# Graph attention on eight cores: a third score bank, zero-tile products in the load phase, moved projections and tail, and reciprocals turned once and spread by transfers

## The chip, the cores and the metric

The kernel runs on all eight cores of one Trainium2 chip. Each core takes two of the sixteen graphs and all of the weights; the cores exchange nothing. The metric is device time in microseconds (us) of the slowest core. The engines of a core are named PE (TensorE, matrix products), PEld (its weight loads), DVE (VectorE), ACT (ScalarE), POOL (GpSimd) and SP (SyncE, which here only issues transfers, one after the other).

## What is computed

For each graph, with x of 512 nodes by 256 features, an adjacency matrix of 512 by 512, and four weights of 256 by 256:

```python
q = heads(x @ Wq); k = heads(x @ Wk); v = heads(x @ Wv)       # 8 heads of 32
scores = einsum('bhnd,bhmd->bhnm', q, k) / sqrt(32)
scores = where(adj, scores, -inf)
attn = softmax(scores, axis=-1)
out = einsum('bhnm,bhmd->bhnd', attn, v)                     # heads side by side: n x 256
y = layernorm(x + relu(out) @ Wo)                            # over the 256 features, no scale, eps 1e-5
```

All of it is float32.

## The kernel before

A core does its two graphs (b = 0, 1) one after the other. A graph has 32 steps: a step s is one tile of 128 nodes against all 512 nodes, for one head. The eight heads stand in two groups g of four; steps 0 to 15 are group 0, steps 16 to 31 group 1. Every engine has a program written out by hand in this order of steps, and semaphores tie the engines together; the position of every piece of work is an `if s == ...` in the loop of its engine.

One step runs through four stages. PE makes the scores in a bank of PSUM (`sc_ps`, L291; one product over 96 rows, because q and k are split into a high and a low float32r part and three combinations are stacked by transfers, L233). DVE adds the mask and takes the row's minimum (L681, `mask_and_min`). ACT takes the exponential with that minimum as bias and sums the row (L576, `exp`; the sum goes to `den`). PE turns the 128 x 512 result in four transposes (L300, `turn`) into one of two banks of `tr_ps`, and ACT (even steps, L586) or DVE (odd steps, L696) copies it to `probs_t`. PE's loop gives out the scores of step s + 3 (AHEAD) ahead of the turn of step s. With two score banks, the scores of step s + 3 wait until DVE has masked step s + 1. DVE copies the turned step s - 3 in its even step s; ACT copies s - 2.

Around these steps stand, on PE: the projections of q and k (L306 for graph 1, L317 to L321 for graph 0 with waits between the parts), of v (L331), the product of the turned probabilities with v (`attend`, L353, half a group at a call), the output projection (L399), and `spread_rden` (L344): for each of the 16 row sums' reciprocals of a group one product with the identity, which spreads a column of `rden` over 32 partitions and 128 columns. ACT copies the spread reciprocals to `rden_t` (L611), and DVE multiplies the rectified attention output with them (`relu`, L731). `av_ps` has two banks, one for each group; q1 and k1 of graph 0, two of the spreads and some output tiles borrow them.

Before the first scores, PE does eight products of a zero tile (`warm`, L427), then the projections of q and k for group 0, chunk by chunk of the contraction as x and the weights land, then q1, the first two scores, k1 and the third scores. ACT makes the high parts, DVE the low parts (L599, L706). Graph 1's last group is finished in three parts by nodes (PARTS: tiles 0 and 1, tile 2, tile 3): `spread_part` (L391), `attend_part` (L376), `relu_part` (L738), `project_out_tile` (L417 to L421), then residual, statistics and normalisation tile by tile (L767, L774, L781, L783, L951 on POOL for the reciprocal root, L788), with the variance taken in three goes (NORMS).

SP's queue in order: loads of x, weights and adjacency; stacking of group 0, x of graph 1, stacking of group 1; the residual x and the adjacency of graph 1; the two stackings of graph 1 (12 transfers each); the second residual x; the output of graph 0; the four output tiles of graph 1, each when it is normalised.

## Time and profile before

| | before |
|---|---|
| median of 3 runs (lowest to highest) | 112.83 us (112.53 to 113.15) |
| the profiled execution's own time | 113.01 us |
| span of its slowest core (core 6) | 110.8 us |
| spans of the eight cores | 108.1 to 110.8 us |
| DVE busy | 82.9 us (75%) |
| ACT busy | 75.1 us (68%) |
| POOL busy | 30.7 us (28%) |
| PE busy | 101.2 us (91%) |
| DMA, mean over the span | 111 GB/s |

The profile is of one execution and of the slowest core. Its times start with that core's first instruction; the execution's own time is 2.2 us above the span. PE's busy time overlaps itself, since products are pipelined and their ends are modelled, so the start of the next product tells more than the length of one.

### The profile page before, as it was taken

The page shows a single profiled execution, that of the slowest core. Times are in us where ns is not written, and L with a number is a line of the kernel's source. Part 1 is how long each engine was busy: PE and PEld are TensorE (multiplying, and loading weights), DVE is VectorE, ACT ScalarE, POOL GpSimd, SP SyncE. Part 2 cuts the span into 40 slices and gives each one's busy share as a digit, 9 for nine tenths or more (in the row PEclk, how much of TensorE's full clock was granted, in tenths as well). Part 3 has the DMA queues.
Part 4 walks back from the last instruction along what each step waited for, and adds up shares of the span by engine and source line. Part 5 has one row for each costly group of instructions (what it writes and reads, how often), then busy time and mean ns, then how long its engine had stood idle before and what let it go on. Part 6 is the DMA issues. An engine that isn't in the chain of part 4 may idle for free.

```text
span 110.8 us, 2337 instructions; the slowest of 8 cores (108.1 to 110.8 us)
## 1 busy us (share of the span) xinstructions
PE 101.2 (91%) x798; PEld 71.4 (64%) x798; DVE 82.9 (75%) x220; ACT 75.1 (68%) x182; POOL 30.7 (28%) x36
## 2 busy tenths in 40 slices
PE   5949999999999999999998999989999999989920
PEld 2325766799788876539995384759965486657810
DVE  0415579997979996468999671998999779576862
ACT  4223246899999899377999966689967868590000
POOL 2000460199000072405185000060000006992420
PEclk9996799999999999999999999999999999999995
DMA  3579478994899389400058820000005000003222
GB/s 61 136 234 328 177 187 202 259 216 116 198 235 327 93 203 206 104 4 0 0 121 203 201 48 0 3 0 6 0 0 189 6 3 0 0 0 126 70 95 95
DMA packets 9082, 12.33 MB, mean 111 GB/s; under 512 B 1072, under 2 KB 4656, under 8 KB 9072
## 3 DMA queue, kind: packets, MB, share of 16 engines
q1 hardware_dynamic: 9072, 12.19, 41.5%
q8 instruction: 6, 0.10, 0.5%
q14 instruction: 4, 0.03, 0.1%
HBM read 5.24 MB, written 1.05 MB: 57 GB/s over the span
## 4 chain that ended last, share of the span: by engine, by line
PE 59%; DVE 9%; issue 6%; ACT 5%; DVEq 1%; POOLq 1%; POOL 1%
PE tr_ps L300 18%; PE sc_ps L291 11%; PE av_ps L353 10%; PE work_ps L331 5%; PE work_ps L306 5%; DVE probs L681 3%; ACT probs L576 3%; PE av_ps L376 3%; PE work_ps L399 3%; DVE probs_t L696 2%; ACT probs_t L586 2%; PE work_ps L344 2%; DVE relu_t L731 1%; PE av_ps L344 1%; DVE row_min L681 1%
## 5 line engine op out<-in xcount | busy, mean ns | idle before, releaser
L576 ACT ACTIVATE probs<-probs,row_min 128x512 f32<-128x512 f32 x64 | 46.3, 725 | 12.0 <-DVE row_min L681 11.8
L681 DVE CUSTOM_DVE_ANT_0 probs<-sc_ps,mask 128x512 f32<-128x512 f32 x64 | 43.3, 684 | 13.8 <-PE sc_ps L291 11.5
L300 PE MATMUL tr_ps<-ident,probs 128*128 128x128 f32 x256 | 39.2, 275 | 1.5 <-DVE probs_t L696 0.4
L300 PEld LDWEIGHTS tr_ps<-ident,probs 128*128 128x128 f32 x256 | 30.9, 140 | 9.3 <-DVE probs_t L696 3.4
L291 PE MATMUL sc_ps<-stacks 96*128 96x512 f32 x60 | 27.5, 459 | 0.6 <-DVE row_min L681 0.5
L696 DVE COPY probs_t<-tr_ps 128x512 f32<-128x512 f32 x32 | 22.0, 686 | 0.0
L586 ACT COPY probs_t<-tr_ps 128x512 f32<-128x512 f32 x32 | 18.4, 575 | 4.0 <-PE tr_ps L300 3.4
L291 PEld LDWEIGHTS sc_ps<-stacks 96*128 96x128 f32 x60 | 11.3, 188 | 8.5 <-issue 4.8
L902 POOL TENSOR_SCALAR mask<-adj_in 128x512 bf16<-128x512 int32 x4 | 7.7, 1930 | 22.4 <-DVE row_min L681 22.4
L576 ACT ACTIVATION_READ_ACCUMULATOR probs<-probs,row_min 128x1 f32 x64 | 12.2, 191 | 0.0
L353 PE MATMUL av_ps<-probs_t,v_sb 128*32 128x512 f32 x96 | 11.5, 595 | 0.0
L917 POOL CAST xt_hi<-relu_t 128x512 fp32r<-128x512 f32 x3 | 1.8, 612 | 30.5 <-DVE relu_t L731 30.4
L599 ACT CAST qk_parts<-work_ps 128x512 fp32r<-128x512 f32 x6 | 3.5, 586 | 2.8 <-PE work_ps L321 2.3
L353 PEld LDWEIGHTS av_ps<-probs_t,v_sb 128*32 128x32 f32 x96 | 2.7, 109 | 4.1 <-issue 4.1
L681 DVE DVE_READ_ACCUMULATOR2_ANT row_min<- 128x1 f32 x64 | 5.3, 83 | 0.0
L331 PE MATMUL work_ps<-w_hi,xt_hi 128*128 128x256 f32 x16 | 5.2, 323 | 0.0
L706 DVE TENSOR_TENSOR qk_parts<-work_ps,qk_parts 128x512 fp32r<-128x512 f32 x6 | 4.1, 687 | 1.4 <-ACT qk_parts L599 1.4
L947 POOL TENSOR_SCALAR w_in<-v_sb,mean_var,rstd 128x256 f32<-128x256 f32 x4 | 4.9, 1226 | 0.2 <-POOL rstd L944 0.2
L892 POOL CAST w_hi<-w_in 128x512 fp32r<-128x512 f32 (+1 forms) x3 | 1.6, 542 | 11.4 <-DMA w_in<-in_L_gnn_Wk 10.1
L427 PE MATMUL sc_ps<-warm 128*128 128x512 bf16 x8 | 3.6, 631 | 1.2 <-DVE warm L803 1.2
L331 PE MATMUL work_ps<-w_lo,xt_hi 128*128 128x256 f32 x16 | 4.5, 281 | 0.0
L331 PE MATMUL work_ps<-w_hi,xt_lo 128*128 128x256 f32 x16 | 4.5, 281 | 0.0
(119 smaller groups left out, 130.4 us busy)
## 6 DMA issues: line engine op xcount, KB each, us to landing
stacks<-qk_parts SPq DMA_DIRECT2D x45, 128.0 KB, 2.4
xt_in<-in_x_t SPq DMA_DIRECT2D x4, 256.0 KB, 3.0
adj_in<-in_adj SPq DMA_DIRECT2D x4, 256.0 KB, 8.0
x_res<-in_x SPq DMA_DIRECT2D x2, 512.0 KB, 4.0
adj_in<-in_adj SPq DMA_DIRECT2D x1, 1024.0 KB, 7.9
out<-w_in SPq DMA_DIRECT2D x1, 512.0 KB, 3.8
out<-adj_in SPq DMA_DIRECT2D x4, 128.0 KB, 1.7
w_in<-in_L_gnn_Wq SPq DMA_DIRECT2D x2, 128.0 KB, 4.8
```

Source lines behind the costliest of these rows:

```text
L291: pe.matmul(sc_ps[:, s % 2, :], stacks[:, 0, HG * g + h, cols(t)], stacks[:, 1, HG * g + h, :], start=True, stop=True).then_inc(s_scored, 1)
L300: last = pe.transpose(tr_ps[:, s % 2, cols(m)], probs[:, s % SLOTS, cols(m)], ident[:])
L306: last = pe.matmul(dst, wp[:, which, c, cols(g)], xp[:, b, c, :], start=(c == 0 and n == 0), stop=(c == DT - 1 and n == 2))
L331: last = pe.matmul(work_ps[:, bank, i * D:(i + 1) * D], xp[:, b, c, cols(t)], wp[:, 2, c, :], start=(n == 0), stop=(n == 3 * DT - 1))
L353: last = pe.matmul(av_ps[h * DK:(h + 1) * DK, g, :], v_sb[:, b, m, c0:c0 + DK], probs_t[g][:, h, m, :], start=(m == 0), stop=(m == NT - 1))
L576: act.activation(probs[:, s % SLOTS, :], probs[:, s % SLOTS, :], ACT.Exp, bias=row_min[:, s:s + 1], scale=-1.0, accum_out=den[:, g, HG * t ...
L586: act.copy(probs_t[g][:, h, :, cols(t)], tr_ps[:, s % 2, :].rearrange("p (m n) -> p m n", m=NT)).then_inc(s_copied_a, 1)
L681: start_met(dve.tensor_tensor_reduce(probs[:, s % SLOTS, :], sc_ps[:, s % 2, :], mask[:, t, :], 1.0, 3.0e38, ALU.add, ALU.min, row_min[:, ...
L696: dve.tensor_copy(probs_t[g][:, h, :, cols(t)], tr_ps[:, s % 2, :].rearrange("p (m n) -> p m n", m=NT)).then_inc(s_copied_v, 1)
L706: dve.tensor_tensor(qk_parts[:, g, LOW[which], :], src, qk_parts[:, g, HIGH[which], :].bitcast(F32), ALU.subtract).then_inc(s_qklo, 1)
L902: start_met(pool.tensor_scalar(mask[:, t, :], adj_in[:, t, :], 0.0, NEG_EDGE, ALU.is_equal, ALU.mult)).then_inc(s_mask, 1)
L947: start_met(pool.tensor_scalar(out_sb[:, t, :], z[:, t, :], mean_var[0][:, t, 0:1], rstd[0][:, t:t + 1], ALU.subtract, ALU.mult)).then_inc ...
```

## The change

The diff has five parts; all of them only move, add or replace instructions. What is computed stays the same.

1. **Three score banks.** `BANKS = 3`, and `sc_ps` has three banks; `av_ps` has one instead of two. The scores of step s + 3 now wait for the mask of step s. The second attention product into `av_ps` must wait for the `relu` of the one before.
2. **Reciprocals.** For the three whole groups, `spread_rden` on PE becomes `turn_rden`, one transpose of the 128 x 16 reciprocals into 16 rows; ACT copies 16 x 128 to `rden_rows`; SP issues four transfers, each from 4 rows to 128 partitions (each row read 32 times), and `relu` waits for those. The parts of the last group keep `spread_part`.
3. **Start.** Two zero-tile products stand after the first chunk of q0, three after the first chunk of k0 (`keep_busy`). q1 is split round the first scores, k1 goes behind them. q0's high and low parts are made for the first tile of 128 columns ahead of the rest; DVE instead of ACT makes the high part of x's second chunk.
4. **Placement.** Projections of v and of graph 1's q and k are spread over other steps; the two halves of `attend` for groups (0,0) and (0,1) now stand together (steps 23 and 1).
5. **Tail.** `relu(1,0)`, the inverses of the parts, statistics and output tiles are in new places, the variance is taken in two goes, step 31 is copied by ACT, and the last output tile's transfer is issued by ACT.

```diff
+    BANKS = 3
-    NORMS = ((0, 1), (1, 2), (2, 4))
+    NORMS = ((0, 2), (2, 4))
+        rden_rows = sb("rden_rows", [GS, NG, P])
-        sc_ps = psum("sc_ps", [P, 2, N])
+        sc_ps = psum("sc_ps", [P, BANKS, N])
-        av_ps = psum("av_ps", [P, NG, N])
+        av_ps = psum("av_ps", [P, N])
+        def bank(b, s):
+            return (STEPS * b + s) % BANKS
...
+            def spread_rden(n, g):                      # on SP
+                sp.wait_ge(s_rden, n + 1)
+                for t in range(NT):
+                    rows = rden_rows[t * HG:(t + 1) * HG, g, :].unsqueeze(1).broadcast_to([HG, DK, P])
+                    sp.dma_start(rden_t[:, g, cols(t)], rows).then_inc(s_rdt[g], 16)
...
             stack(1, 0)
+            spread_rden(0, 0)
             stack(1, 1)
+            spread_rden(1, 1)
             sp.wait_ge(s_z, 2)
             sp.dma_start(x_res[:], x_d[1]).then_inc(s_xres, 16)
+            spread_rden(2, 0)
...
-                if b or s >= 2:
-                    pe.wait_ge(s_masked, STEPS * b + s - 1)
+                if b or s >= BANKS:
+                    pe.wait_ge(s_masked, STEPS * b + s + 1 - BANKS)
...
-                for t in range(NT):
-                    for h in range(HG):
-                        s = t * HG + h
-                        last = pe.matmul(dst[h * DK:(h + 1) * DK, cols(t)],
-                                         rden[:, g, s:s + 1].broadcast_to([P, DK]), ident[:],
-                                         start=True, stop=True)
-                last.then_inc(s_spread, 1)
+                dst = rows_bank(b, g)
+                pe.transpose(dst[:GS, :P], rden[:, g, :], ident[:]).then_inc(s_spread, 1)
...
+            def keep_busy(n):
+                for _ in range(n):
+                    pe.matmul(sc_ps[:, 0, :], warm[:, :P], warm[:], start=True, stop=True)
-            for c in range(DT):
-                project_qk_first(0, 0, work_ps[:, 1, :], (c,))
-                project_qk_first(1, 0, work_ps[:, 0, :], (c,))
-            project_qk_first(0, 1, av_ps[:, 0, :])
+            project_qk_first(0, 0, work_ps[:, 1, :], (0,))
+            keep_busy(2)
+            project_qk_first(1, 0, work_ps[:, 0, :], (0,))
+            keep_busy(3)
+            project_qk_first(0, 0, work_ps[:, 1, :], (1,))
+            project_qk_first(1, 0, work_ps[:, 0, :], (1,))
+            project_qk_first(0, 1, av_ps[:], (0,))
             pe.wait_ge(s_const, 3)
             scores(0, 0)
             scores(0, 1)
-            project_qk_first(1, 1, av_ps[:, 1, :])
             scores(0, 2)
...
-                        if s == 20:
+                        if s == 23:
                             copied(0, GS)
-                            pe.wait_ge(s_qklo, 4)
-                            spread_rden(0, 0)
+                            pe.wait_ge(s_qklo, 7)
+                            turn_rden(0, 0)
                             attend(0, 0, (0, 1))
                         if s == 23:
                             attend(0, 0, (2, 3))
...
-                        if s == 3:
+                        if s == 1:
                             copied(1, 0)
-                            pe.wait_ge(s_rden, 1)
+                            pe.wait_ge(s_relu, 1)
                             attend(0, 1, (0, 1))
-                        if s == 6:
+                        if s == 1:
                             pe.wait_ge(s_vc, 3)
-                            spread_rden(0, 1)
+                            turn_rden(0, 1)
                             attend(0, 1, (2, 3))
...
-                        if s == 24:
+                        if s == 28:
                             pe.wait_ge(s_z, 2)
                             spread_part(0)
-                        if s == 26:
                             attend_part(0)
                         if s == 30:
                             spread_part(1)
+                            attend_part(1)
+                        if s == 29:
                             project_out_tile(0)
                         if s == 31:
-                            attend_part(1)
-            project_out_tile(1)
+                            project_out_tile(1)
+                        if s == 31:
+                            project_out_tile(2)
+                        if s == 31:
+                            project_out_base(3)
             spread_part(2)
             attend_part(2)
-            project_out_tile(2)
-            project_out_tile(3)
+            project_out_last(3)
```

The output projections of graph 0 stand at steps 10, 13, 15 and 17 of graph 1 (before: 12, 13, 15, 16), the halves of graph 1's q and k at steps 9, 11, 13, 15, 15, 17, 18 and 21 of graph 0 (before: 9 to 12 and 14 to 17), and the v products at 3, 4, 6, 8, 26, 27, 29 and 31 (before: 2, 3, 5, 6, 25, 26, 28, 29). On DVE, `relu(0,0)` goes from step 29 to 30, `relu(0,1)` from 11 to 9, `relu(1,0)` from 26 to 29, the residual sums to step 22, the statistics to 25, and the inverses of parts 0 and 1 from steps 23 and 28 to 31.

## Rows read from the trace of the kernel before

**Rows 1.** The spans of cores 0 and 6, and their mean granted TensorE clock.
```profile
core 0: 109.6 us, clock 1.000
core 6: 110.8 us, clock 0.972
```

**Rows 2.** All waits: engine and line, releaser: total us, times, longest.
```profile
DVE probs L681 <- PE sc_ps L291: 11.5, 10, 2.4
```

**Rows 3.** The chain that ended last, core 6: start us, us, what.
```profile
21.61 0.24 PE sc_ps L291
...
22.43 0.71 PE work_ps L331 x6
...
23.38 0.44 PE tr_ps L300 x4
...
29.02 0.70 PE work_ps L306 x3
...
42.46 1.01 PE av_ps L344 x32
43.47 1.72 PE av_ps L353 x16
...
82.69 1.85 PE av_ps L353 x16
...
88.81 0.44 PE sc_ps L291
```

**Rows 4.** Timeline of the start, core 6: start, us, instruction, [idle <- releaser].
```profile
10.45 0.63 PE L319 MATMUL work_ps<-xt_hi,w_lo 128*128 128x512 f32 x1
14.49 0.69 DVE L681 CUSTOM_DVE_ANT_0 probs<-sc_ps,mask 128x512 f32<-128x512 f32 x1 [1.30 <-PE sc_ps L285]
15.11 1.26 DVE L687 TENSOR_SCALAR mask<-adj_in 128x512 bf16<-128x512 int32 x1
```

**Rows 5.** Stretches of core 6: length, busy us of each engine, PEclk, DMA share, GB/s.
```profile
6.00:8.00 2.00, 0.47 (x2) 0.19 (x1) 0.42 (x1) 0.41 (x1) 0.00 (x0) 1.00 0.81 257
10.00:12.00 2.00, 2.00 (x6) 1.58 (x5) 0.77 (x2) 1.05 (x2) 0.40 (x1) 0.50 0.94 342
```

**Rows 6.** Timeline of core 0 in the same phase.
```profile
10.14 0.39 PE L319 MATMUL work_ps<-xt_hi,w_lo 128*128 128x512 f32 x1
```

**Rows 7.** Timeline of core 6 behind an attention product.
```profile
45.80 0.69 DVE L681 CUSTOM_DVE_ANT_0 probs<-sc_ps,mask 128x512 f32<-128x512 f32 x1 [2.32 <-PE sc_ps L291]
46.41 0.69 DVE L696 COPY probs_t<-tr_ps 128x512 f32<-128x512 f32 x1
47.16 0.66 PE L300 MATMUL tr_ps<-ident,probs 128*128 128x128 f32 x4
...
59.80 0.50 PE L291 MATMUL sc_ps<-stacks 96*128 96x512 f32 x1
```

**Rows 8.** Timeline of SP: the first stacking of graph 1 (start, us, issues).
```profile
36.75 9.14 SPq L233 DMA_DIRECT2D stacks<-qk_parts  x12
```

**Rows 9.** Transfers, whole span: size, issue to landing.
```profile
stacks<-qk_parts SPq DMA_DIRECT2D x45, 128.0 KB, 2.4
```

**Rows 10.** Queue in 37:45 (stacks), then 104:111 (outputs): packets, MB, share of 16 engines.
```profile
q1 hardware_dynamic: 799, 1.31, 71.9%
...
q1 hardware_dynamic: 576, 0.52, 22.2%
```

**Rows 11.** Timeline of the tail, core 6.
```profile
93.52 1.93 PE L376 MATMUL av_ps<-probs_t,v_sb 128*32 128x256 f32 x32
100.49 1.08 PE L376 MATMUL av_ps<-probs_t,v_sb 128*32 128x128 f32 x32
101.50 0.38 PE L419 MATMUL work_ps<-w_hi,xt_hi 128*128 128x256 f32 x1
101.96 0.59 PE L421 MATMUL work_ps<-w_in,relu_t 128*128 128x256 f32 x2
106.03 0.43 DVE L774 BATCH_NORM_STATS2 stats<-tr_ps 128x6 f32<-128x256 f32 x1
```

More of the change, by code:

```diff
@@ L135, in build @@
         s_rden = sem("s_rden")
+        s_rdt = [sem(f"s_rdt{g}") for g in range(NG)]
         s_relu = sem("s_relu")
@@ L191, in av_part @@
         def av_part(p):
-            return (av_ps[:, LAST_G] if p < 2 else sc_ps[:, 1])[:, nodes(p)]
+            return (av_ps[:] if p < 2 else sc_ps[:, bank(1, STEPS - 1)])[:, nodes(p)]
         def part_of(t):
@@ L282, in scores @@
                     for n, (qp, kp) in enumerate(((HIGH[0], HIGH[1]), (LOW[0], HIGH[1]), (HIGH[0], LOW[1]))):
-                        if s == 0:
-                            pe.wait_ge((s_qkhi, s_qklo, s_qklo)[n], (2, 1, 2)[n])
-                        last = pe.matmul(sc_ps[:, s % 2, :], qk_parts[rows, 0, qp, cols(t)],
+                        if s == 0 and n == 0:
+                            pe.wait_ge(s_qkhi, 1)
+                            pe.wait_ge(s_q0hi, 1)
+                        if s == 0 and n == 1:
+                            pe.wait_ge(s_q0lo, 1)
+                        if s == 0 and n == 2:
+                            pe.wait_ge(s_qklo, 1)
+                        if s == 1 and n < 2:
+                            pe.wait_ge((s_qkhi, s_qklo)[n], 2)
+                        last = pe.matmul(sc_ps[:, bank(b, s), :], qk_parts[rows, 0, qp, cols(t)],
                                          qk_parts[rows, 0, kp, :], start=(n == 0), stop=(n == 2))
@@ L290, in scores @@
                     pe.wait_ge(s_stack[g][h], STACKED * (b + (0 if g == 0 and h == 0 else 1)))
-                pe.matmul(sc_ps[:, s % 2, :], stacks[:, 0, HG * g + h, cols(t)],
+                pe.matmul(sc_ps[:, bank(b, s), :], stacks[:, 0, HG * g + h, cols(t)],
                           stacks[:, 1, HG * g + h, :], start=True, stop=True).then_inc(s_scored, 1)
@@ L335, in project_v, with turn_rden @@
                     last.then_inc(s_v, 1)
[L337 removed]
+            def turn_rden(b, g):
                 pe.wait_ge(s_recip, 2 * b + g + 1)
[L340 to L347 removed]
+                dst = rows_bank(b, g)
+                pe.transpose(dst[:GS, :P], rden[:, g, :], ident[:]).then_inc(s_spread, 1)
             def attend(b, g, ms):
@@ L358, in copied @@
             def copied(b, s):
-                pe.wait_ge(s_copied_a, STEPS // 2 * b + s // 2)
-                pe.wait_ge(s_copied_v, STEPS // 2 * b + s // 2)
+                every = b == 1 and s == STEPS
+                pe.wait_ge(s_copied_a, STEPS // 2 * b + s // 2 + (1 if every else 0))
+                pe.wait_ge(s_copied_v, STEPS // 2 * b + s // 2 - (1 if every else 0))
             def attend_part(p, ms=range(NT)):
@@ L610, in copy_rden @@
                 act.wait_ge(s_spread, 2 * b + g + 1)
-                act.copy(rden_t[:, g, :], spread_bank(b, g)).then_inc(s_rden, 1)
+                act.copy(rden_rows[:, g, :], rows_bank(b, g)[:GS, :P]).then_inc(s_rden, 1)
             def copy_part_rden(p):
@@ L681, in mask_and_min @@
                 start_met(dve.tensor_tensor_reduce(
-                    probs[:, s % SLOTS, :], sc_ps[:, s % 2, :], mask[:, t, :], 1.0, 3.0e38,
+                    probs[:, s % SLOTS, :], sc_ps[:, bank(b, s), :], mask[:, t, :], 1.0, 3.0e38,
                     ALU.add, ALU.min, row_min[:, s:s + 1])).then_inc(s_masked, 1)
```

229 lines of the change are left out of this document (132 added, 97 removed).

## The prediction

> **What bounds the kernel now.** I read the list of cores first. Core 6 is the slowest at 110.8 us with a mean clock of 0.972, core 0 needs 109.6 us at 1.000 [rows 1]: about 1.2 us of the slowest core is a stretch at a lower clock. The stretches place it: in 6 to 8 us PE is busy 0.47 us, and in 10 to 12 us its granted clock is 0.50, the 1.2 GHz level [rows 5]. A projection product takes 0.63 us there and 0.39 us on core 0 at full clock [rows 4, 6].
>
> The waits name one big pair that touches the path: DVE's mask waits for scores, 11.5 us in ten waits [rows 2]. The chain of waits says where this counts. It runs through PE in repeating pieces: a turn 0.44, scores 0.23, half a v projection 0.71, half a q or k projection 0.70, half an attention product 1.72 to 1.85, a spread of reciprocals 1.01 [rows 3]. A plain step costs PE 0.67 us. DVE needs 0.61 for a mask and 0.61 for a copy in every second step, so 0.91 a step [rows 7]. So where an extra stands in each step PE is the limit, and where none stands DVE is, and PE waits. I cut the span at three points of the chain: the end of graph 0's step 9 with its projection (29.02 + 0.70 = 29.7) [rows 3], the end of the turn of graph 1's step 1 (59.8, the next scores) [rows 7], and the start of attention (1,0) (82.7) [rows 3]. The four parts last 29.7, 30.1, 22.9 and 28.1 us.
>
> **Part 1, the start (before 29.7).** Products of zero tiles fill most of the 1.5 us hole before k0, so I take the clock to stay at its upper level. q0 and k0 end then 0.7 us earlier than on core 6: three products of the second k0 chunk at some 0.2 us less each. The scores no longer wait for all of q1 (0.7 us) but only for its first chunk, and the first low part needs 128 columns instead of 512. I work out the first mask at 13.2 against 14.49 [rows 4], a gain of 1.3. Another 1.0 comes behind it. Before, the next 5 us are DVE's: a mask of the adjacency that took 1.26 us [rows 4] and two low parts stand in steps 0 to 3. These low parts move to steps 3 and 7, where PE has extras and DVE has slack. PE's work itself is unchanged (q1's second chunk and k1 only come later). Bounds: 0.4 (clock falls anyway, DVE stays the limit) to 3.0. I take 2.3, which puts step 9's end at 27.4.
>
> **Part 2, graph 0 to step 1 of graph 1.** PE's list is the same but for one spread: 24 steps at 0.67 = 16.1, seven halves of q and k at 0.70 = 4.9, four halves of v = 2.8, two halves of attention = 3.6, and 1.01 for the spread, together 28.4 of the 30.1 measured; 1.7 was idle. The transpose of 16 columns costs one piece of a turn, 0.11, so 0.9 goes. New is a wait at step 23: `turn_rden` needs graph 1's seventh low part, which DVE makes in its step 25, behind a high part on ACT. From the scores of step 25 on I get 0.8 us in which PE stands, with attention and all later scores queued behind it. Against that, 0.5 of the old idle time lay at places where now projections stand, and 0.5 more where a third bank lets scores go out before the previous mask is done. After: 28.9, a gain of 1.2 (bounds 0.2 and 2.2).
>
> **Part 3, to attention (1,0).** Before 22.9: 18 steps 12.1, attention 3.6, spread 1.0, four output products at 0.71, 19.5 in all, and 3.4 idle. After, attention (0,1) stands in one block of 3.7 us at step 1. Behind an attention product the first mask starts 0.68 us after the first scores, and DVE had idled 2.32 us [rows 7, 2]. A third bank gives DVE one mask (0.61) more of stock in the block, yet the block is twice as long, so DVE starves once for some 2 us instead of twice for 1.5 to 2.5. Then nine steps without extras follow: DVE masks steps 5 to 9 with two copies and `relu(0,1)` (8 x 0.61), and step 10's turn starts some 2.0 us after its mask (copy, then turn 0.75 behind it [rows 7]); this makes 8.0 us where PE's nine steps need 6.0. So 2.0 us idle there and 0.4 elsewhere, 18.6 + 2.4 = 21.0. I take 21.3, a gain of 1.6 (bounds 0.5 and 2.5).
>
> **Part 4, attention (1,0) to the end.** Before, it is 23.3 us to the last tile's statistics at 106.03 [rows 11] and 4.8 behind them. After: half of attention 1.85, three steps 2.0 and 0.3 for the first scores behind it, transpose and second half 1.85: 6.0 to point E, at step 22 (before, this point lay at 88.81 with step 22 still to come [rows 3]). From E, DVE does ten pieces at 0.61 in order: mask 26 (starting 0.68 after E), copy, masks 27 and 28, copy, mask 29, `relu(1,0)`, mask 30, copy, mask 31; then means 0.4 and the inverse 0.2: E + 7.4. PE has done six steps by E + 5.1 and its `spread_part(0)` waits for that inverse, with turns 29 to 31 behind it: 2.3 us lost. Then PE runs 0.5 + 1.86 (attention of part 0, [rows 3, 11] have 1.93 busy) + three turns 1.3 + spreads 0.7 + attention of parts 1 and 2 at 1.0 each + four output tiles at 0.9 to 1.0 ([rows 11]: 101.50 to 102.5), with 0.7 of relu on the way: last product at E + 18.1, statistics at E + 18.7, as `relu_part(2)` and two normalisations stand ahead of them. 6.0 + 18.7 = 24.7 against 23.3. The last two output transfers are issued from two queues, which I put at 0.2; two variance rounds instead of three change nothing on the path, as the last round was already of two tiles. Part 4 loses 1.2 (bounds: a loss of 3.0, a gain of 0.7 without PE's wait).
>
> **The transfers of reciprocals.** They add twelve issues to SP. The stackings of graph 1 take 9.14 us for twelve issues [rows 8], 0.76 each, and one lands 2.4 after its issue [rows 9]. SP reaches the first spread at about 45.5, behind the stacking, and needs 4 x 0.6 to issue (my estimate, since a stack's 0.76 holds back-pressure of its 128 KB); relu(0,0) wants it at 50.9. The second waits behind the next 12 stacks, to 59.6, and is wanted at 64.8. The third goes out after the 512 KB load of the residual x, 1 us before E, and is wanted at E + 4.3. At 0.6 x 3 + 2.4 = 4.2 each lands in time with 0.4 to 1.2 us to spare. None of this kind is in the trace. From below it costs nothing; the top is rival C. As the margins are slim and each late one stalls DVE with masks queued behind it and PE behind these, I take 1.0 in all.
>
> **Sum.** 2.3 + 1.2 + 1.6 - 1.2 - 1.0 = 2.9. The profiled execution took 113.0, so 110.1 after it; the median of before lies 0.2 below the profiled one: **109.9 us**, own range 108.3 to 111.3.
>
> **Rivals.**
> A, nothing is late: the landings hide wholly and half of PE's wait at `spread_part(0)` goes, since DVE is ahead. For it: DVE has idle time before that point. Against it: ten pieces of DVE are counted out of the order of the code. 109.9 - 1.0 - 1.1 = 107.8.
> D, the zero tiles don't do what they are for: the granted clock still falls between the loads, as in [rows 5]. For it: k0 comes late on core 6 and some 1 us of hole stays. 109.9 + 1.2 = 111.1.
> B, the gain is waited away: the blocks of 3.7 us starve DVE at step 23 too (0.9), and all DVE-bound stretches in graph 1 grow to their bound (1.1), with 0.6 more in the tail: 112.5.
> C, the other side: each spread transfer reads only 4 rows of SBUF, and is worked off by 4 of the 16 DMA engines. It writes 128 packets of 512 bytes, so four transfers are 512 packets, 128 on each of four engines. A packet took 43 ns with outputs of 1 KB (0.222 x 7 x 16 us / 576) and 115 ns with stacks of mostly 2 KB (0.719 x 8 x 16 / 799) [rows 10]. At 43 ns this is 5.5 us instead of 1.4, and the landings come 7.5 us after the first issue: the first relu is 2.1 late, the second 0.2 more, the third 2.7 with the residual's packets ahead. 5.0 in place of my 1.0 gives 113.9; at 115 ns the four take 14.7 us, and the first and third relu each come some 9 us later still: over 125. It decides from about 40 ns a packet on; at 25 ns it costs 1 to 2. For it: the source has four partitions, which none of the transfers in the trace has. Against it: a 512-byte packet should be shorter than a 1 KB one.
> The Trainium skill (DMA: Bandwidth & Descriptors, section "Why a DMA increments its semaphore by 16 and not by 1") says that the number of engines is the largest up to 16 that divides the slowest dimension of both sides; for 4 rows to 128 that is four, which is rival C's split. No transfer before shows it, as stacks have 32 rows on both sides.
>
> **Chances.** Forecast 0.52, A 0.14, D 0.10, B 0.11, C 0.13. No change means within 0.5%, 112.3 to 113.4, about what a measurement of this kernel can tell apart. All of the forecast, A and D are faster, of B 0.03; B gives 0.06 and C 0.02 to no change; the rest of B and C, 0.13, is slower. Faster 0.79, same 0.08, slower 0.13. The range 107.6 to 113.2 leaves out the lower end of A and most of C.
>
> **What would show it.** First mask at 13.2 or before and PEclk 1.00 throughout (part 1). One PE wait of 0.8 us at step 23. DVE idle before masks below 9 us in all. `spread_part(0)` behind DVE's inverse by about 2 us. If `relu` L731 waits for a transfer by over 1 us at each of its three places, C holds. The forecast is wrong if the parts' sum is under 1 us, or if the largest wait is at a place I did not name.

## The result and the profile after

The kernel after took 123.98 us (median of 4 runs, 122.86 to 126.85), the kernel before 112.94 us (4 runs, 112.53 to 113.15). The ratio is 1.083, 95% interval 1.077 to 1.089: the change made the kernel slower by 8%, where 109.9 us was forecast. (The ratios here leave out executions in which a whole die ran slower or which lie over 1.5% above the kernel's fastest; the medians don't, so the two differ by up to 1.5%.)

The waits of the profiled execution on core 3, its slowest (engine and line, what it waited for: total us, times, longest):

```profile
DVE relu_t L795 <- DMA rden_t<-rden_rows: 7.1, 3, 2.8
PEld tr_ps L327 <- DVE probs_t L760: 8.0, 9, 3.1
PE tr_ps L327 <- DVE probs_t L760: 5.0, 8, 2.8
PE work_ps L416 <- DVE rden L787: 4.9, 1, 4.9
DVE probs L745 <- PE sc_ps L318: 10.0, 10, 3.6
```

The last row answers to [rows 2]: DVE's wait for scores has hardly changed, 10.0 for 11.5. The others are new. `relu` waits for its reciprocals at each of its three places; behind DVE the turns wait (5.0, and 0.4 in before) and the tail's `spread_part(0)` waits 4.9. That last wait is about the sum of two: the 2.0 that remains without the transfers (pe_spread, below) and the 2.76 that the third `relu` stands just ahead of it.

SP's timeline on the same core (start, us, issues):

```profile
45.78 5.25 SPq L252 DMA_DIRECT2D rden_t<-rden_rows  x4
52.63 7.61 SPq L243 DMA_DIRECT2D stacks<-qk_parts  x12
64.13 5.07 SPq L252 DMA_DIRECT2D rden_t<-rden_rows  x4
```

And the chain of waits through the second group (start us, us, what):

```profile
63.85 0.26 ACT rden_rows L670
...
64.13 0.58 SPq L252
...
64.75 0.59 SPq L252
...
65.40 1.65 SPq L252
...
67.09 5.61 DMA rden_t<-rden_rows
...
72.72 0.07 DVE relu_t L795
```

Four issues take 5.1 to 5.3 us, not 2.4: the first two 0.6 each, the third already 1.65; the transfers ahead are then still under way, and I read it so that they hold it back. From the first issue to the start of `relu` it is 8.6 us here (64.13 to 72.72), 9.1 at the first group and 8.6 at the third. The forecast had 4.2. Nothing of the first issue is late: `rden_rows` was copied 0.02 us before.

What the DMA engines do meanwhile, in 64 to 73 us (busy tenths and GB/s in 40 slices, then the queue's packets, MB and share of 16 engines):

```profile
DMA  0002001111111111122122111222111111100000
GB/s 0 0 0 73 0 0 27 25 27 23 25 25 27 25 27 18 32 68 48 41 43 43 43 48 43 61 80 71 55 55 30 27 23 27 25 23 23 7 0 0
...
q1 hardware_dynamic: 528, 0.26, 13.4%
```

A packet takes 0.134 x 9 x 16 / 528 = 37 ns, near the 43 ns of [rows 10]. But the engines are never busy above 2 tenths (four of 16 would be 0.25), and one transfer alone moves 23 to 27 GB/s where the stackings of [rows 10] moved 164 (1.31 MB in 8 us).

The stretches of PE's stalls (length, then busy us and instructions of PE, PEld, DVE, ACT and POOL, PEclk, DMA share, GB/s):

```profile
70.00:74.00 4.00, 1.76 (x10) 1.15 (x10) 1.95 (x7) 1.65 (x5) 0.45 (x1) 1.00 0.09 22
74.00:78.00 4.00, 3.32 (x16) 3.14 (x16) 3.05 (x10) 3.82 (x9) 1.44 (x2) 0.62 0.01 2
100.00:104.00 4.00, 0.94 (x20) 0.97 (x24) 2.93 (x12) 0.00 (x0) 2.80 (x4) 0.78 0.00 0
104.00:108.00 4.00, 4.00 (x46) 2.52 (x39) 1.12 (x2) 1.56 (x4) 3.82 (x4) 0.79 0.01 4
```

PE is busy 1.76 and 0.94 us of 4, and behind each stall the granted clock falls to 0.50, the 1.2 GHz level, for some 3 us; a stretch of 4 us shows the mean of both levels. It is so on the other cores too: at the first stall (2.7 to 2.8 us) the clock fell on six of eight, at the second (4.5 to 4.9 us) on all. Behind the second, PE runs the attention of part 0 in 2.80 us against 1.93 in [rows 11]. This second price of a late transfer was in no term of the sum.

By the prediction's own cut points (before on core 6, after on core 3, and `pe_spread`, an experiment told below, on core 2; us):

```
part                        before  forecast   after   pe_spread
1, to step 9's end            29.7    27.4      28.8     28.7
2, to attention (0,1)         30.1    28.9      32.9     29.7
3, to attention (1,0)         22.9    21.3      25.2     22.0
4, to the end                 28.1    29.3      33.5     31.8
span                         110.8   106.9     120.4    112.2   (the forecast without its 1.0 for transfers)
```

The parts compare different cores, and the cores are apart by themselves (in before the first mask stands at 12.0 to 14.5 us), so a few tenths mean nothing. In pe_spread PE does 2.7 us more than the forecast's kernel: three spreads of reciprocals, one each in parts 2, 3 and 4, at the 0.9 that the prediction took for them.

### The profile page after: what moved, and what is told of

The parts are those of the page before. It is cut to its first block, busy times and chain, and to the rows that moved or that the text cites. A ratio compares the mean times of both kernels' runs of the same rounds, so it can differ in the third digit from the quotient of the medians.

```text
span 120.4 us, 2176 instructions; the slowest of 8 cores (117.1 to 120.4 us)
## 1 busy us (share of the span) xinstructions
PE 101.0 (84%) x710; PEld 72.2 (60%) x710; DVE 82.7 (69%) x221; ACT 73.6 (61%) x182; POOL 30.3 (25%) x35
## 4 chain that ended last, share of the span: by engine, by line
PE 48%; DVE 12%; DMA 9%; issue 7%; SPq 4%; ACT 1%; POOLq 1%; DVEq 1%; POOL 1%; ACTq 0%
PE tr_ps L327 17%; DMA rden_t<-rden_rows 9%; PE sc_ps L318 8%; PE av_ps L374 6%; PE work_ps L358 5%; DVE probs L745 5%; SPq L252 4%; PE work_ps L333 4%; DVE probs_t L760 3%; PE work_ps L424 3%; PE av_ps L401 2%; PE work_ps L416 1%; DVE qk_parts L770 1%; POOLq L59 1%; POOL rstd L1024 1%
## 5 line engine op out<-in xcount | busy, mean ns | idle before, releaser
L327 PE MATMUL tr_ps<-ident,probs 128*128 128x128 f32 x256 | 40.7, 282 | 5.5 <-DVE probs_t L760 5.0
L327 PEld LDWEIGHTS tr_ps<-ident,probs 128*128 128x128 f32 x256 | 31.5, 144 | 14.7 <-DVE probs_t L760 8.0
L318 PE MATMUL sc_ps<-stacks 96*128 96x512 f32 x60 | 28.2, 470 | 1.2 <-DVE row_min L745 1.2
L645 ACT COPY probs_t<-tr_ps 128x512 f32<-128x512 f32 x33 | 19.0, 576 | 5.8 <-PE tr_ps L327 5.4
L760 DVE COPY probs_t<-tr_ps 128x512 f32<-128x512 f32 x31 | 21.3, 686 | 0.1
L318 PEld LDWEIGHTS sc_ps<-stacks 96*128 96x128 f32 x60 | 11.9, 198 | 5.3 <-issue 3.5
L675 ACT COPY rden_t<-work_ps 128x128 f32<-128x128 f32 (+1 forms) x3 | 0.9, 302 | 11.3 <-PE work_ps L416 11.3
L467 PE MATMUL sc_ps<-warm 128*128 128x512 bf16 x13 | 6.0, 623 | 1.2 <-DVE warm L867 1.2
L795 DVE SCALAR_TENSOR_TENSOR relu_t<-av_ps,rden_t 128x512 f32<-128x512 f32 x3 | 2.1, 691 | 7.1 <-DMA rden_t<-rden_rows 7.1
L416 PE MATMUL work_ps<-ident,rden 128*32 128x128 f32 x32 | 1.9, 351 | 4.9 <-DVE rden L787 4.9
```

The costliest lines, as they stand in the source:

```text
L318: pe.matmul(sc_ps[:, bank(b, s), :], stacks[:, 0, HG * g + h, cols(t)], stacks[:, 1, HG * g + h, :], start=True, stop=True).then_inc(s_sco ...
L327: last = pe.transpose(tr_ps[:, s % 2, cols(m)], probs[:, s % SLOTS, cols(m)], ident[:])
L467: pe.matmul(sc_ps[:, 0, :], warm[:, :P], warm[:], start=True, stop=True)
L645: act.copy(probs_t[g][:, h, :, cols(t)], tr_ps[:, s % 2, :].rearrange("p (m n) -> p m n", m=NT)).then_inc(s_copied_a, 1)
L760: dve.tensor_copy(probs_t[g][:, h, :, cols(t)], tr_ps[:, s % 2, :].rearrange("p (m n) -> p m n", m=NT)).then_inc(s_copied_v, 1)
```

## Experiments

All ratios are to the kernel before, run beside each on the same chip, with 95% intervals. A kernel named X_Y is X with one more edit.

### Whose fault: the transfers alone, or the rest

**pe_spread** is after without the transfers: the 16 small products and ACT's copy of 128 x 512 are back, at after's places.

```diff
-                pe.transpose(dst[:GS, :P], rden[:, g, :], ident[:]).then_inc(s_spread, 1)
+                for t in range(NT):
+                    for h in range(HG): ...   # as in before's spread_rden
-                dve.wait_ge(s_rdt[g], 16 * NT * (b + 1))
+                dve.wait_ge(s_rden, 2 * b + g + 1)
```

> The changed kernel, but with the reciprocals of the whole groups spread by 16 products on PE and copied by ACT, as before; no transfers of reciprocals, all else stays. Theory T (the transfers land late, 8.6 to 9 us after the first issue, and DVE, PE and then the clock pay for it): the three waits of relu for transfers (7.1 us) and the stretches at the 1.2 GHz level behind them go, PE gets 2.7 us more work; 109 to 111 us. Rival R (the new order costs by itself: attention blocks of 3.6 us, the wait at the first part's inverse): 3 to 5 us come back at most, it stays at 118 or above.

Measured: 1.020 (1.010 to 1.030), 114.7 us: between the two expectations, as the waits go but the rest doesn't gain. **before_transfers** is before with only the transfers in place of the products:

> The kernel before with one part of the change alone: one transpose for the three whole groups, 16 x 128 copied, four transfers from 4 rows to 128 partitions each, at the same places of SP's queue. Positions of relu stay (steps 29, 11, 26). Theory T: each landing comes 8.5 us after its first issue; relu is late at two or three places and the time is 117 to 122 us, as in the changed kernel. Rival R: the transfers are hidden where the order is the old one; 111 to 114 us.

Measured: 1.125 (1.108 to 1.142), above the expected 117 to 122 us; its `relu` waits 12.0 us for transfers in three places. So transfers in place of products cost 6.3% in after (1.083 less 1.020, 7.1 us; by the profiles' spans 120.4 - 112.2 = 8.2), and 12.5% in before. The rest of the change loses 2%. By the prediction's sum it was to gain 3.9 us (2.3 + 1.2 + 1.6 - 1.2), of which 2.7 are the spreads that pe_spread puts back, so 1.2 were forecast for pe_spread.

### Why the transfers are slow: rows, packets or bytes

**wide_rows** turns each four rows by themselves, so that one transfer of 256 KB replaces four: 128 packets of 2 KB instead of 512 of 512 bytes, still from 4 rows.

```diff
-                for t in range(NT):
-                    rows = rden_rows[t * HG:(t + 1) * HG, g, :].unsqueeze(1).broadcast_to([HG, DK, P])
-                    sp.dma_start(rden_t[:, g, cols(t)], rows).then_inc(s_rdt[g], 16)
+                rows = rden_rows[:, g, :].unsqueeze(1).broadcast_to([HG, DK, N])
+                sp.dma_start(rden_t[:, g, :], rows).then_inc(s_rdt[g], 16)
```

> The changed kernel with wide rows: four small transposes put the reciprocals into 4 rows of 512, and one transfer instead of four spreads them (128 packets of 2 KB instead of 512 packets of 512 bytes, the same 256 KB). If the price goes by packets (some 20 ns each, one after the other), the landing comes 2.7 + 2 us after the issue, nothing waits over 1 us, and the time is 109 to 112. If it goes by bytes from four partitions (256 KB in some 7 us), it lands as late as now: 122 to 125.

Measured: 1.210 (1.199 to 1.221), slower than after. Its chain has one piece for the second group, and the DMA engines and GB/s in 70 to 84 us (40 slices) are:

```profile
70.62 12.02 DMA rden_t<-w_in
...
DMA  0000012222222222222222222222222222100000
GB/s 0 0 0 0 0 29 23 23 23 29 23 29 29 23 23 23 23 23 23 23 29 23 23 29 23 29 29 23 23 23 23 23 23 23 23 0 0 0 0 0
```

A quarter of the packets takes longer, not shorter: the same 23 to 29 GB/s, 2 tenths of the engines, all through. Both expectations failed (109 to 112, or 122 to 125 us). Fewer packets don't help. It is worse than after, and two things changed for that: one transfer is in flight instead of up to four, and a packet has 2 KB; these runs don't tell the two apart.

**sixteen_rows** is after with the source alone changed: each transfer reads all 16 rows and writes each to 8 partitions. Bytes, packets and issues are after's. (The factors land on the wrong heads; that part of the computation is left out.)

```diff
-                    rows = rden_rows[t * HG:(t + 1) * HG, g, :].unsqueeze(1).broadcast_to([HG, DK, P])
+                    rows = rden_rows[:, g, :].unsqueeze(1).broadcast_to([GS, P // GS, P])
```

> The kernel after with one edit: each of the four transfers of a group of reciprocals reads all 16 rows of rden_rows, each to 8 partitions, instead of 4 rows, each to 32 partitions. Bytes, packets (128 of 512 bytes a transfer), number of issues, waits and places are the same; the scaling factors land on the wrong heads, so that this part of the computation is left out. Theory E (few source rows bound the transfer: 4 rows are worked off at about 25 GB/s, 64 KB in 2.7 us): with 16 rows a group lands 3.5 to 5 us after its first issue instead of 8.6 to 9.1, the waits of relu for its transfer shrink from 7.1 us in all to under 2, and the time is 115 to 118 us. Theory F (what bounds them is the number of packets or of bytes that one queue of SP works off, whatever rows they come from): the landing stays at 8 to 9 us and the time at 122 to 126 us.

Measured: 1.010 (1.003 to 1.017), 114.1 us. No `relu` waits for a transfer, on any core. The engines and GB/s in 64 to 69 us (40 slices; the stackings end at 65.5), with the issues' landing:

```profile
DMA  9969997599983454534545345553455531000000
GB/s 229 213 164 229 229 246 180 148 246 213 229 213 86 115 106 90 103 107 115 107 86 98 98 115 115 94 102 94 111 106 98 98 82 37 0 0 0 0 0 0
...
rden_t<-rden_rows SPq DMA_DIRECT2D x4, 64.0 KB, 2.3
```

3 to 5 tenths busy, 82 to 115 GB/s, each transfer landed 2.3 us after its issue, and SP issues the four in 2.5 to 3.3 us instead of 5.1. With the source alone changed, a single transfer's 23 to 27 GB/s have become 82 to 115 (with several in flight), and 256 KB in one transfer take 4.3 instead of 12.0 us (wide_sixteen_early, below): three to four times the rate for four times the rows. The cause is the number of source rows, and not bytes, packets, issues or SP's queue. It is also the cleanest price of the late transfers: 1.083 less 1.010 is 7.3%, 8.2 us. By the rule that the prediction cited (the Trainium skill, "DMA: Bandwidth & Descriptors", section "Why a DMA increments its semaphore by 16 and not by 1"), 4 rows to 128 partitions use four engines, and 16 rows sixteen. The traces agree: the share of 16 engines is 0.23 in 72 to 82 us of wide_rows, 3.7 engines, and 0.87, 14 engines, in 89.5 to 91.5 us of wide_sixteen_early, with the same bytes and packets; at 25 and 96 GB/s each engine moves some 7 GB/s in both. That it is the engines and not, say, a partition's own read rate isn't separated by these runs, as both go with the rows.

### The clock behind the stalls

**filled_stalls** is after with products of zero tiles where PE stands idle, 12 ahead of the turn of graph 1's step 9 and 20 ahead of `spread_part(0)`.

```diff
+                    if last and s == 9:
+                        pe.wait_ge(s_vc, 4)
+                        fill(12)
                     turn(b, s)
...
+                            pe.wait_ge(s_rden, 3)
+                            fill(20)
                             spread_part(0)
```

> The kernel after with two fillings: 12 products of zero tiles (512 columns each) into a free bank ahead of the turn of graph 1's step 9, where PE stood idle for 2.8 us, and 20 ahead of spread_part(0), where it stood for 4.9 us. They take the place of idle time and give no result. Theory K (part of the loss is PE at its lower clock behind each stall: 3.4 us at 0.5 cost up to 1.7 us of PE work each time): the granted clock stays near 1.00 in 74 to 78 and in 102 to 106 us and the time falls by 1.5 to 3.5 us, to 120.5 to 122.5. Theory L (only the waits themselves cost, and the slower PE is hidden behind DVE): the clock stays up but the time does not move by over 0.5 us, 123.5 to 124.5.

Measured: 1.058 (1.051 to 1.066) against 1.083, so 2.5% (1.5 to 3.5 with both intervals), 2.8 us. The waits for transfers are still there (the longest 2.8); the same kinds of stretch, on core 5:

```profile
74.00:78.00 4.00, 3.82 (x30) 3.35 (x30) 3.87 (x11) 4.00 (x11) 0.10 (x1) 1.00 0.00 0
100.00:104.00 4.00, 3.97 (x61) 2.92 (x61) 1.13 (x3) 1.56 (x4) 3.69 (x4) 1.00 0.00 0
104.00:108.00 4.00, 3.68 (x57) 3.18 (x56) 1.88 (x6) 2.04 (x5) 2.43 (x3) 1.00 0.15 54
```

PEclk is 1.00 where after had 0.62 to 0.79. Some 30% of after's loss (2.5 of 8.3 points) is the clock behind two stalls, not the stalls.

### Why the rest gains nothing: banks, blocks, the tail

**pe_spread_two_banks** uses two of the three score banks (`% BANKS` becomes `% 2`, and the wait goes back by one mask).

> The same as the kernel with the spread on PE, but the scores go round two of the three banks and wait for the mask of step s + 1, as before; what the third bank is worth. If the bank gives 0.5 us at each place where DVE sets the pace: 1 to 2 us slower than with three. If scores are never late for want of a bank: the same within 0.3 us.

Measured: 1.033 (1.017 to 1.049) against pe_spread's 1.020 (1.010 to 1.030). The intervals overlap, and the ratio of this kernel rests on two executions; the third bank is worth some 1% or nothing.

**pe_spread_split** moves the halves of the first two attention products apart again, `attend(0, 0, (0, 1))` to step 20 and the second half of (0,1) to step 4; ACT's copy of the spread reciprocals follows from step 2 to 6.

> The kernel pe_spread with the halves of the first two attention products apart again: (0,0) at steps 20 and 23 of graph 0, (0,1) at steps 1 and 4 of graph 1, instead of whole at steps 23 and 1. Theory Y (a block of 3.6 us starves DVE of scores for 4 us, and what DVE loses there is missing in the stretches without extras behind it): DVE's idle time ahead of masks falls by 2 to 3 us and the time by 1 to 2.5 us, to 112.2 to 113.7. Theory Z (three banks cover the blocks as well as two cover the halves): the time stays within 0.5 us of pe_spread's 114.7.

Measured: 1.021 (1.015 to 1.027). No change within 1% or so: the blocks are not what loses.

**pe_spread_early** changes only DVE's order in the tail.

```diff
-                        if s == 29:
+                        if s == 26:
                             relu(1, 0)
-                        if s == 31:
+                        if s == 27:
                             node_mean_var()
-                        if s == 31:
+                        if s == 27:
                             invert_part(0)
```

> The kernel pe_spread (after, with whole groups' reciprocals spread by products instead of transfers; 114.7) with DVE's order in the tail changed: relu(1,0) behind mask 26 instead of 29, the means and the inverse of part 0 behind mask 27 instead of 31; the inverse of part 1 stays. Theory W (PE's wait of 2.0 us for that inverse and the lower clock behind it, 3.2 us at 0.5, are what the tail loses): the wait goes, the granted clock stays at 1.00 in 94 to 100 us, and the time falls by 2 to 3.5 us to 111.2 to 112.7, no longer slower than before. Theory X (DVE's ten pieces are the limit there whatever their order): PE waits as long for other pieces and the time stays at 114 to 115.

Measured: 0.998 (0.994 to 1.002) against 1.020: 2.2%, 2.5 us. In pe_spread PE's timeline (core 2) and stretches are

```profile
94.52 0.64 PE L419 MATMUL work_ps<-ident,rden 128*32 128x128 f32 x16 [2.03 <-DVE rden L790]
94.96 3.21 PE L404 MATMUL av_ps<-probs_t,v_sb 128*32 128x256 f32 x32
...
96.00:98.00 2.00, 2.00 (x23) 0.79 (x13) 0.00 (x0) 0.78 (x3) 2.00 (x2) 0.50 0.00 0
```

and in pe_spread_early (core 3)

```profile
92.97 0.64 PE L419 MATMUL work_ps<-ident,rden 128*32 128x128 f32 x16
93.43 1.91 PE L404 MATMUL av_ps<-probs_t,v_sb 128*32 128x256 f32 x32
...
94.00:96.00 2.00, 2.00 (x34) 1.25 (x23) 0.59 (x5) 1.24 (x4) 2.00 (x3) 1.00 0.03 8
```

The wait of 2.03 us is the one that the prediction put at 2.3. What it left out stands in the second row: the attention of part 0 takes 3.21 us instead of 1.91, since the clock has fallen to 0.50 behind the wait. All eight cores of pe_spread have this wait; the clock fell on four, and these are its four slowest (110.9 to 112.2 us, the others 109.6 to 110.5). In pe_spread_early it fell there on none.

### The start: zero tiles, and twelve small products in a row

**before_fill** is before with only the zero-tile products added (two ahead of k0's first half, three behind it).

> The kernel before with only the zero-tile products added, two ahead of k0's first half and three behind it, as in after. Theory M: the slowest core's start at a low clock goes and the time falls by 0.7 to 1.3 us, to 111.6 to 112.3. Theory N: no change, 112.6 to 113.3.

Measured: 0.990 (0.986 to 0.995), and once more beside the last kernel below:

> before_fill once more, to stand beside wide_in_pairs on the same chip. It had 0.990 of before with the clock above 0.99 on all cores; expected again 0.986 to 0.995. If wide_in_pairs comes out lower by over 0.5%, the change with 16-row transfers and the start and tail mended is worth more than its zero tiles alone; if not, the zero tiles are all that it has to give.

Measured: 0.994 (0.989 to 0.998). In its first profile all eight cores have a mean clock of 0.991 to 1.000 and take 108.1 to 109.9 us. In the second profile the clock fell on one core, at 18 to 22 us, behind a wait of PE of 1.11 us for a stacking. This part of the change does what was forecast, about 0.6 to 1%, and is the only part tested by itself that gains.

**pe_spread_no_fill** takes the same products out of pe_spread (the two `keep_busy` lines).

> The kernel pe_spread without the five products of zero tiles that stand between the first projections (114.7 with them). Theory M (they hold the clock up through the loads as forecast): without them the granted clock falls to 0.50 for some 3 us on most cores in the first 16 us and the time rises by 0.7 to 1.5 us, to 115.4 to 116.2. Theory N (they do little: the clock falls in some executions and cores with them as without, and the first mask stays near 14 us either way): within 0.5 us of 114.7.

Measured: 1.018 (1.010 to 1.025, resting on two executions) against 1.020 (1.010 to 1.030). No difference is seen, but one of the size of before_fill's gain isn't excluded either. One thing in the new start could eat up the gain. On core 0 of after (PE's timeline, then stretches):

```profile
11.06 3.52 PE L312 MATMUL sc_ps<-qk_parts 32*128 32x512 f32 x12
14.51 1.11 PE L327 MATMUL tr_ps<-ident,probs 128*128 128x128 f32 x4
...
10.00:12.00 2.00, 1.97 (x8) 1.06 (x7) 1.30 (x3) 0.97 (x2) 1.00 (x2) 1.00 0.99 355
...
14.00:16.00 2.00, 2.00 (x8) 1.40 (x7) 1.87 (x6) 0.98 (x4) 0.93 (x1) 0.50 0.90 205
```

In 10 to 12 us, where [rows 5] had 0.50, the clock is at 1.00 now. But the scores 0 to 3 stand in one row, twelve products of 32 rows, and behind them the clock falls although PE was never idle. It does so in 12 to 20 us on five of eight cores of after and of pe_spread each, and on none of before_fill's first profile, where six products of 128 rows stand between two sixes of 32 rows. Whether it costs time is another matter: the slowest cores of both (core 3 of after, core 2 of pe_spread) are not among the five.

**early_spaced** is pe_spread_early with `project_qk_first(0, 1, av_ps[:], (1,))` between scores 1 and 2 and k1's first chunk between scores 2 and 3.

> The kernel pe_spread_early (112.8) with PE's first scores spaced out: q1's second chunk stands between scores 1 and 2 and k1's first chunk between scores 2 and 3, where pe_spread_early (as after) has the twelve products of 32 rows of scores 0 to 3 in one row and these chunks behind the first turn. In the profiles so far the granted clock fell to 0.50 in 12 to 20 us on 5 of 8 cores of after and of pe_spread and on none of before with the zero tiles, whose scores stand apart. Theory S (the row of twelve 32-row products is what the clock falls behind): the clock stays at 1.00 in 12 to 20 us on at least 7 of 8 cores and the time falls by 0.8 to 1.8 us, to 111.0 to 112.0. Theory U (it falls there for another reason, or DVE hides it): the dips stay or the time moves by less than 0.5 us from 112.8.

Measured: 1.005 (1.002 to 1.009) against 0.998: a miss, as 0.8 to 1.8 us less were expected. The clock falls on two cores instead of six, but there it stays at 0.50 for over 6 us (15.5 to 22), where the five falls behind the row of twelve in pe_spread_early last some 3 us (the sixth stands at 19 to 23 us, behind a wait of PE of 3.10 us for a stacking).

What a fall costs can be read from the start of step 9's projection. In pe_spread_early the five cores with the early, short fall reach it at 26.4 to 27.5 us, the two without one at 27.1 and 27.6, and the sixth at 30.3. In early_spaced the two cores with the long fall reach it at 30.1 us, the others at 26.2 to 27.9. So a short fall at 13 to 18 us costs nothing that shows, and a long or late one some 3 us. The cores with such a one are the slowest: 111.6 and 111.7 us in early_spaced, where the other six take 107.7 to 109.4. The edit made the falls fewer, but those that were left were the costly ones.

### The change with its transfers mended

With 16 source rows, the whole computation can be kept: DVE writes each inverse four times, four products turn it into 16 rows of 512, and one transfer spreads each row to 8 partitions.

```diff
-                dve.reciprocal(rden[:, g, :], den[:, g, :]).then_inc(s_recip, 1)
+                dve.reciprocal(rden_four[:, g], den[:, g, :].unsqueeze(2).broadcast_to([P, GS, GS // HG])).then_inc(s_recip, 1)
...
-                for t in range(NT):
-                    rows = rden_rows[t * HG:(t + 1) * HG, g, :].unsqueeze(1).broadcast_to([HG, DK, P])
-                    sp.dma_start(rden_t[:, g, cols(t)], rows).then_inc(s_rdt[g], 16)
+                rows = rden_rows[:, g, :].unsqueeze(1).broadcast_to([GS, P // GS, N])
+                sp.dma_start(rden_t[:, g, :], rows).then_inc(s_rdt[g], 16)
```

**wide_sixteen_early** has this and pe_spread_early's tail.

> The whole computation, as after, with the transfers made to read 16 rows: the inverse is written four times over by DVE, four small products turn it into 16 rows of 512 (row 4h+c holds head h, copy c), and one transfer of 256 KB spreads each row to 8 partitions; DVE's order in the tail is that of pe_spread_early. Theory E (few source rows are what made the transfers slow; 16 rows worked off at about 100 GB/s): 256 KB land 3.5 to 5 us after their one issue, no relu waits, and the time is 110.8 to 112.5 us, at or a little below pe_spread_early's 112.8 as PE is spared three spreads of 1.0 us. Rival (packets of 2 KB are slow in themselves, as the one transfer from 4 rows in such packets took 12.1 us): landing over 8 us and a time of 118 us or more.

Measured: 1.024 (1.017 to 1.030), 116.0 us: the landing as expected, the time not (110.8 to 112.5). Its chain shows both (core 4):

```profile
87.78 4.29 DMA rden_t<-w_in
92.10 0.06 DVE relu_t L798
```

4.3 us instead of wide_rows' 12.0 for the same 256 KB in the same packets. But this `relu` was moved up by three masks and waits 1.38 us for it; PE stalls behind it, and the clock falls to 0.50 on six of eight cores in 91 to 100 us. **wide_sixteen_spaced** leaves `relu(1,0)` behind mask 29, moves only `invert_part(0)` up, and spaces the first scores as early_spaced does.

> The whole computation with the transfers from 16 rows (one of 256 KB a group, landing 4.3 us after its issue), relu(1,0) where after has it (behind mask 29), the inverse of part 0 alone moved up to mask 27, and the first scores spaced out as in early_spaced. Theory E: no relu waits for its transfer by over 0.3 us (wide_sixteen_early's waited 1.4 us because its relu was moved up by three masks), no lower clock in the tail, and with 1.0 us of PE saved at each of three places the time is 110.5 to 112.0. Rival: relu(1,0) behind mask 29 holds attend_part(0) up as the inverse did before, PE stands for over 1.5 us there, the clock falls, and the time is 113 or more.

Measured: 0.994 (0.990 to 0.999), 113.3 us. No `relu` waits for its transfer, but the time is above the 110.5 to 112.0 expected. One core's clock falls at the start, for over 6 us again (the spans of cores 6 and 7, and their clocks):

```profile
core 6: 107.3 us, clock 0.988
core 7: 110.7 us, clock 0.954
```

**wide_in_pairs** puts k1's first chunk ahead of scores 2, so that six products of 128 rows stand between two sixes of 32.

> wide_sixteen_spaced (0.994 of before) with one product moved: k1's first chunk stands ahead of scores 2 instead of behind them, so that the 32-row products come as six, six products of 128 rows, six, as in before_fill, whose clock stayed up on all cores. In wide_sixteen_spaced seven cores took 106.7 to 108.3 us and the eighth, whose clock fell to 0.50 at about 15 us, 110.7. Theory S: no core's clock falls in 12 to 20 us, the slowest span is 108 to 109 us and the ratio to before is 0.975 to 0.988. Theory U: one or two cores fall as before and the ratio stays at 0.990 to 0.998.

Measured: 0.986 (0.979 to 0.993), 111.8 us: the fastest here, below both kernels. The ratio is in the range of the first expectation, its condition isn't met: the clock still fell on two cores of its profile, on one behind the loads at 8 to 12 us and on one at 17 to 22 us after PE had idled 0.94 us for a stacking. Its interval overlaps that of before_fill_again on the same chip (0.989 to 0.998), so that the change is worth more than its zero tiles is likely and not shown.

## Why the prediction was wrong, point by point

- **The transfers (1.0 taken, 8.2 measured: after less sixteen_rows).** This is the step that failed, and the largest term of the miss. The sum took "0.6 x 3 + 2.4 = 4.2" from the stackings of [rows 8, 9], which read 32 rows; from 4 rows it is 8.6 to 9.1. Rival C named this mechanism. By its own margins its three waits are 2.1, 2.3 ("0.2 more" than the first: 7.5 less the 5.2 from 59.6 to 64.8) and 2.7; measured were 2.25, 2.05 and 2.76, 7.1 in all. Its sum slipped: it counted the second as 0.2 and so 5.0 in place of 7.1, which would have given 116.0 and not 113.9. It got 0.13 of the chance because "a 512-byte packet should be shorter than a 1 KB one". It is, 37 against 43 ns, but the time of a packet was no fixed number: with 2 KB packets it is 0.23 x 10 x 16 / 123 = 0.30 us in wide_rows against the 0.115 of the stacks. What stayed was the rate from four rows, about 25 GB/s with one transfer in flight, whatever the packets. That C's waits came out near was in part luck, as its landing of 7.5 us was too early by 1.1 to 1.6. And C priced the waits only, without the 2.8 us of clock behind them that filled_stalls gave back.
- **The rest (3.9 forecast to be gained, 1.1 lost in sixteen_rows).** Without late transfers the kernel would still have been 1.010 of before, outside the prediction's range. So of the 12.3 us between forecast and result (1.083 of 112.8 is 122.2) some 7 are the transfers, and some 5 the four parts. pe_spread's 1.020 against 1.010 says that the 2.7 us of PE work spared are worth about 1.1 us (the intervals overlap). The parts, by the table of cut points, against the kernel before:
- **Part 1 (2.3 forecast, 0.9 measured).** The clock in 8 to 12 us stayed up as forecast, and k0's chunk no longer runs at half clock. The first mask came at 14.04 us on core 3, not at 13.2, and of the 1.0 expected behind it some 0.5 came. "PEclk 1.00 throughout" was wrong for five of eight cores: there the fall moved to 12 to 20 us. But core 3 isn't one of them, so the clock isn't what it lacks. Even the 0.9 is doubtful: it sets core 3 against core 6, the latest of before. By the median of eight cores the projection of step 9 starts at 27.1 us in before, 27.3 in after and 27.1 in pe_spread, so that no gain is left; what takes up the zero tiles' gain stays open.
- **Part 2 (1.2 forecast).** 0.9 of it is the spread, which pe_spread does again; 0.3 is left for it, and 0.4 is measured. The wait at step 23 is 0.61 us of idle time where 0.8 was forecast. The places and the third bank, 1.0 in the sum, weren't separated here.
- **Part 3 (1.6 forecast).** Less the spread's 0.9 it is 0.7, and pe_spread gains 0.9: about right. The two halves apart give the same time (pe_spread_split), so the block of 3.7 us costs nothing that shows, but gains nothing either.
- **Part 4 (a loss of 1.2 forecast, with the spread 2.1; 3.7 in pe_spread).** The place and the wait were right (2.3 forecast, 2.03 measured). The price was wrong: on the slowest cores PE runs on at half clock behind it. From `spread_part(0)` to the first output product it takes 4.34 us on core 2 (94.52 to 98.86) and 2.71 in pe_spread_early (92.97 to 95.68), 1.6 more, as much as this part missed. Moving `relu`, the means and the inverse on DVE gives 2.5 back, wait and clock together.
- **Signs.** All three `relu` waited over 2 us, which was C's sign. DVE's idle time before masks was 10.0 us, not below 9. The forecast needed 2.9 us of gain to survive; it had 1.0 for a kind of transfer of which no row existed, with a rival at 5.0 worked out beside it, and the range ended at 113.2, below that rival.

## What to carry to other kernels

A transfer that spreads few rows to many partitions went here at a rate that follows its source rows: give the source 16 rows (four small products and a wider inverse made them here) before counting on it, and measure the first one of its kind. A stall of PE of 2 us or more can cost more than the stall, since the clock often falls behind it (1.6 us more behind one of 2.0); filling two longer stalls with products of no use gave 2.8 us back. Where the time is the slowest core's, an edit that saves most cores from a fall of the clock can save nothing, and a sum of parts is to be taken from the median core as well as from the slowest. And when an experiment puts one term of a sum back, take that term out of the forecast before comparing.

## What the runs showed of the hardware

- One transfer from 4 rows of SBUF to 128 partitions moved 23 to 29 GB/s, in packets of 512 bytes and of 2 KB alike; from 16 rows 82 to 115 GB/s with several in flight, and 256 KB in 2 KB packets landed in 4.3 us against 12.0. The share of 16 engines was 0.23 (wide_rows, 72 to 82 us) against 0.87 (wide_sixteen_early, 89.5 to 91.5 us).
- The third of four such issues held SP for 1.65 us, against 0.58 and 0.59 for the first two, and four took 5.1 us (2.5 to 3.3 from 16 rows, the same packets and bytes).
- The granted clock fell to 0.50 behind twelve products of 32 rows in a row though PE was busy 1.97 of 2 us and more, on five of eight cores of after and of pe_spread each; with six products of 128 rows between two sixes it fell at this place on none or one (before_fill twice, wide_in_pairs), and on that one behind a wait of about 1 us.
- At stalls of PE the clock fell on four and on six of eight cores (2.0 us, pe_spread and sixteen_rows), on six (2.7 to 2.8 us, after) and on all (4.5 to 4.9 us, after). Most falls lasted some 3 us, some over 6. The falls at the start that lasted some 3 us and began at 13 to 16 us cost nothing that shows at step 9; one at 19 us and two of over 6 us cost some 3 us each.
